# Second attention of a perceiver block on one core: GpSimd masks the last 1280 of each head's 4096 weights

### What is the reference?

```python
Q = (x_text @ Wq).reshape(Bb, Tt, H, DH)                  # 256 tokens, H = 4, DH = 32
K = (x_vision @ Wk).reshape(Bb, Gg, H, DH)                # 4096 context rows
scores = jnp.einsum('bthd,bghd->bhtg', Q, K) / np.sqrt(DH).astype(np.float32)
scores = jnp.where(vision_mask[:, None, None, :], scores, -jnp.inf)
topv, topi = jax.lax.top_k(scores, K_TOP)                 # K_TOP = 32
probs = jax.nn.softmax(topv, axis=-1)
attn = jnp.zeros_like(scores).at[bi, hi, ti, topi].set(probs)
attn_mean = attn.mean(axis=1)
V = x_vision @ Wv
c_t = jnp.einsum('btg,bgd->btd', attn_mean, V)
```

### What was edited?

In rounds 0 to 6 VectorE masks only the first 2816 weights (`DVE_COLS`), without the sum. GpSimd masks the other 1280 in two operations: a comparison of the scores with the 32nd greatest, written over the scores, and a product with the weights. The softmax sum now comes from the 32 kept scores: ScalarE takes their exponential (`top_e`), and VectorE sums it (`share`). ScalarE's scaling waits for both masks. In round 6 ScalarE scales and GpSimd adds the back half of the 4096, and VectorE takes the front half; `weigh_top(6)` now stands inside `find(7)`, after 24 of its 32 pieces. Round 7 is masked by VectorE alone, in eight pieces of 512 that alternate with their additions into `AM`, and its exponential is taken in eight pieces. Round 1's search waits for its scores piece by piece.

```diff
--- before.py
+++ after.py
@@ -224,6 +224,7 @@
         AMT = wqkv[:, :, 0:4 * P].rearrange("p n (u t) -> p n u t", u=4)
         m8 = sb("m8", [P, 2, 32], F32, big)
+        top_e = sb("top_e", [P, 2, 32], F32, big)
         big.close()
         moe = ExitStack()
         Gh = sb("Gh", [P, 8, T], F32, moe)
@@ -247,6 +248,7 @@
         moe.close()
         bank = lambda b: PS[:, b, :]
+        DVE_COLS, BACK = slice(0, 2816), slice(M // 2, M)
         at = lambda *tags: {tag: n + 1 for n, tag in enumerate(tags)}
         LN = at("ln0", "ln1", "ln2", "ln3", "xin", "ln4", "nout", "ln5", "ln6")
@@ -1054,6 +1056,7 @@
                     act.wait_ge(S("A_full"), CH * n + c + 1)
                     if c == 0 and n >= 3:
                         act.wait_ge(S("top_weighed"), n - 2)
+                        act.wait_ge(S("rest_weighed"), n - 2)
                     nc.scalar.activation(Asc[:, n % 3, c * 512:(c + 1) * 512], bank(c % 4), ACT.Copy, scale=32 ** -0.5)\
                         .then_inc(S("A_copied"), 1)
@@ -1063,14 +1066,17 @@
             for n in range(8):
                 t, h = divmod(n, 4)
                 act.wait_ge(S("top_found"), n + 1)
-                nc.scalar.activation(EB[:, n % 2, :], Asc[:, n % 3, :], ACT.Exp, bias=small[:, 64 + n % 2:65 + n % 2])\
-                    .then_inc(S("E_ready"), 1)
+                nc.scalar.activation(top_e[:, n % 2, :], m8[:, n % 2, :], ACT.Exp, bias=small[:, 64 + n % 2:65 + n % 2])\
+                    .then_inc(S("top_exp"), 1)
+                for part in [slice(0, M)] if n < 7 else [slice(g * 512, (g + 1) * 512) for g in range(8)]:
+                    nc.scalar.activation(EB[:, n % 2, part], Asc[:, n % 3, part], ACT.Exp,
+                                         bias=small[:, 64 + n % 2:65 + n % 2]).then_inc(S("E_ready"), 1)
                 if n + 2 < 8:
                     keep_scores(n + 2)
-                if n >= 6:
+                if n == 7:
                     continue
                 act.wait_ge(S("r_ready"), n + 1)
-                act.wait_ge(S("r_ready"), n + 1)
+                act.wait_ge(S("rest_weighed"), n + 1)
                 if h == 0:
                     if t == 1:
@@ -1079,7 +1085,8 @@
                     nc.scalar.activation(AM[:, :], EB[:, n % 2, :], ACT.Copy, scale=small[:, 66 + n % 2:67 + n % 2])\
                         .then_inc(S("E_scaled"), 1)
                 else:
-                    nc.scalar.activation(EB[:, n % 2, :], EB[:, n % 2, :], ACT.Copy, scale=small[:, 66 + n % 2:67 + n % 2])\
+                    part = BACK if n == 6 else slice(0, M)
+                    nc.scalar.activation(EB[:, n % 2, part], EB[:, n % 2, part], ACT.Copy, scale=small[:, 66 + n % 2:67 + n % 2])\
                         .then_inc(S("E_scaled"), 1)
             for g in range(8):
                 keep_turned(act, 1, g)
@@ -1238,11 +1245,19 @@
                     .then_inc(S("absmax_all"), 1)
                 pool.wait_ge(S("absmax_all"), n + 1)
-            for n in range(6):
+            for n in range(7):
                 t, h = divmod(n, 4)
+                pool.wait_ge(S("E_ready"), n + 1)
+                rest = slice(DVE_COLS.stop, M)
+                nc.gpsimd.tensor_scalar(Asc[:, n % 3, rest], Asc[:, n % 3, rest], m8[:, n % 2, TOP - 1:TOP], None,
+                                        ALU.is_ge).then_inc(S("rest_kept"), 1)
+                pool.wait_ge(S("rest_kept"), n + 1)
+                nc.gpsimd.tensor_tensor(EB[:, n % 2, rest], EB[:, n % 2, rest], Asc[:, n % 3, rest], ALU.mult)                    .then_inc(S("rest_weighed"), 1)
+                pool.wait_ge(S("rest_weighed"), n + 1)
                 pool.wait_ge(S("E_scaled"), n + 1)
+                part = BACK if n == 6 else slice(0, M)
                 if h > 0:
-                    nc.gpsimd.tensor_tensor(AM[:, :], AM[:, :], EB[:, n % 2, :], ALU.add).then_inc(S("E_added"), 1)
+                    nc.gpsimd.tensor_tensor(AM[:, part], AM[:, part], EB[:, n % 2, part], ALU.add).then_inc(S("E_added"), 1)
                     pool.wait_ge(S("E_added"), 3 * t + h)
                 if h == 3:
                     nc.gpsimd.sem_inc(S("AM_ready"), 1)
@@ -1567,12 +1582,16 @@
                 a, k8 = Asc[:, n % 3, :], m8[:, n % 2, :]
                 for c in range(M // PART):
-                    if n == 0 and c % (512 // PART) == 0:
-                        dve.wait_ge(S("A_copied"), c * PART // 512 + 1)
+                    if n < 2 and c % (512 // PART) == 0:
+                        dve.wait_ge(S("A_copied"), CH * n + c * PART // 512 + 1)
                     elif c == 0:
                         dve.wait_ge(S("A_copied"), CH * (n + 1))
+                    if n == 7 and c == 24:
+                        weigh_top(6)
                     last = nc.vector.max(cand[:, 8 * c:8 * c + 8], a[:, PART * c:PART * (c + 1)])
                 link(last)
+                if n >= 2:
+                    dve.wait_ge(S("rest_weighed"), n - 1)
                 for rnd in range(TOP // 8):
                     src, top = cand if rnd == 0 else cand_left, k8[:, 8 * rnd:8 * rnd + 8]
                     link(nc.vector.max(top, src))
@@ -1611,29 +1630,50 @@
             def weigh_top(n):
+                s = n % 2
+                dve.wait_ge(S("E_ready"), n + 1)
+                link(stt(EB[:, s, DVE_COLS], Asc[:, n % 3, DVE_COLS], m8[:, s, TOP - 1:TOP], EB[:, s, DVE_COLS],
+                         ALU.is_ge, ALU.mult))
+                nc.vector.sem_inc(S("top_weighed"), 1)
+                share(n)
+
+            def share(n):
+
                 t, s = n // 4, n % 2
-                dve.wait_ge(S("E_ready"), n + 1)
-                link(stt(EB[:, s, :], Asc[:, n % 3, :], m8[:, s, TOP - 1:TOP], EB[:, s, :], ALU.is_ge, ALU.mult,
-                         accum_out=small[:, 68 + s:69 + s]))
-                nc.vector.sem_inc(S("top_weighed"), 1)
+                dve.wait_ge(S("top_exp"), n + 1)
+                link(nc.vector.tensor_reduce(small[:, 68 + s:69 + s], top_e[:, s, :], AX, ALU.add))
                 link(nc.vector.reciprocal(small[:, 68 + s:69 + s], small[:, 68 + s:69 + s]))
                 ts(small[:, 66 + s:67 + s], small[:, 68 + s:69 + s], 0.25, tmask[:, t:t + 1], ALU.mult, ALU.mult)\
                     .then_inc(S("r_ready"), 1)
             for n in range(8):
                 find(n)
-                if n >= 1:
+                if 1 <= n < 7:
                     weigh_top(n - 1)
                 settle(n)
             dve.wait_ge(S("r_ready"), 7)
             dve.wait_ge(S("E_added"), 4)
-            link(stt(AM[:, :], EB[:, 0, :], small[:, 66:67], AM[:, :], ALU.mult, ALU.add))
-            weigh_top(7)
+            front = slice(0, BACK.start)
+            link(stt(AM[:, front], EB[:, 0, front], small[:, 66:67], AM[:, front], ALU.mult, ALU.add))
+            share(7)
             dve.wait_ge(S("r_ready"), 8)
+            groups = [slice(g * 512, (g + 1) * 512) for g in range(8)]
+
+            def weigh_last(g):
+                dve.wait_ge(S("E_ready"), 8 + g)
+                stt(EB[:, 1, groups[g]], Asc[:, 1, groups[g]], m8[:, 1, TOP - 1:TOP], EB[:, 1, groups[g]],
+                    ALU.is_ge, ALU.mult).then_inc(S("last_weighed"), 1)
+
+            weigh_last(0)
             for g in range(8):
-                ks = slice(g * 512, (g + 1) * 512)
-                stt(AM[:, ks], EB[:, 1, ks], small[:, 67:68], AM[:, ks], ALU.mult, ALU.add).then_inc(S("AM_ready"), 1)
+                if g + 1 < 8:
+                    weigh_last(g + 1)
+                dve.wait_ge(S("last_weighed"), g + 1)
+                if groups[g].start == BACK.start:
+                    dve.wait_ge(S("E_added"), 5)
+                stt(AM[:, groups[g]], EB[:, 1, groups[g]], small[:, 67:68], AM[:, groups[g]], ALU.mult, ALU.add)\
+                    .then_inc(S("AM_ready"), 1)
             dve.wait_ge(S("film_in"), 16 * 18)
```

### Where does the old version spend its time?

How to read it: one execution, slowest core, us unless ns; L and a number is a source line. 1 busy time by engine, 2 the same in 40 slices (tenths; PEclk the granted TensorE clock), 3 DMA queues, 4 the chain that set the end, 5 groups by cost and what they waited for, 6 DMA issues and landing times.

```text
span 805.0 us, 10463 instructions
## 1 busy us (share of the span) xinstructions
PE 598.2 (74%) x3609; PEld 415.2 (52%) x3614; DVE 522.4 (65%) x1003; ACT 367.1 (46%) x627; POOL 227.8 (28%) x165
## 2 busy tenths in 40 slices
PE   3968899999998995694424695755904947479997
PEld 1447666666665662382312332323604636369997
DVE  1674378887777752389734479999588261356776
ACT  2412366666555664022212475665633203256664
POOL 3000000699800000250810000444040000059996
PEclk9989899999999998697655698887965989569999
DMA  7979106547465321703240000000000594000000
GB/s 191 153 86 139 18 12 77 66 57 89 58 79 67 94 77 41 256 15 99 82 139 18 1 0 0 1 1 0 1 0 0 195 421 193 0 2 1 2 1 15
DMA packets 33571, 55.25 MB, mean 69 GB/s; under 512 B 13128, under 2 KB 28232, under 8 KB 31312
## 3 DMA queue, kind: packets, MB, share of 16 engines
q1 hardware_dynamic: 33456, 54.56, 31.0%
q10 hardware_dynamic: 64, 0.03, 0.0%
HBM read 38.55 MB, written 1.31 MB: 50 GB/s over the span
## 4 chain that ended last, share of the span: by engine, by line
DVE 28%; PE 16%; issue 5%; ACT 4%; POOL 3%; DVEq 0%; ACTq 0%; POOLq 0%
DVE y L1574 5%; DVE EB L1616 4%; POOL prod L1228 3%; PE PS L808 3%; PE PS L819 2%; DVE euc L1738 2%; DVE h_part L1722 2%; DVE hw L1739 2%; ACT h_part L996 2%; PE PS L905 1%; DVE euc L1737 1%; PE PS L676 1%; DVE m L1578 1%; DVE zT L1580 1%; PE PS L865 1%
## 5 line engine op out<-in xcount | busy, mean ns | idle before, releaser
L1363 DVE TENSOR_REDUCE mxp<-PS 128x1 f32<-128x1024 f32 x128 | 151.2, 1219 | 45.8 <-PE PS L570 45.3
L987 ACT ACTIVATE prob<-PS 128x512 f32<-128x512 f32 x256 | 139.0, 595 | 78.2 <-PE PS L578 77.6
L578 PE MATMUL PS<-qst,kst 128*128 128x256 f32 x512 | 92.6, 301 | 10.9 <-DMA qst<-rows 8.0
L578 PEld LDWEIGHTS PS<-qst,kst 128*128 128x128 f32 x512 | 74.7, 189 | 47.6 <-ACT prob L987 30.8
L570 PE MATMUL PS<-kst,qst 128*128 128x512 f32 x256 | 76.8, 418 | 9.4 <-DVE k_lo L1306 7.2
L1245 POOL TENSOR_TENSOR AM<-AM,EB 128x4096 f32<-128x4096 f32 x4 | 35.4, 8854 | 126.2 <-ACT EB L1082 126.2
L595 PE MATMUL PS<-prob,vst 128*17 128x256 f32 x1024 | 68.1, 384 | 0.9 <-ACT prob L987 0.9
L905 PE MATMUL PS<-z_part,gu_part 128*128 128x256 f32 x432 | 63.0, 299 | 5.6 <-POOL gu_part L1255 5.6
L905 PEld LDWEIGHTS PS<-z_part,gu_part 128*128 128x128 f32 x432 | 57.3, 202 | 6.5 <-issue 6.0
L1574 DVE MAX8 y<-Asc 128x8 f32<-128x128 f32 x256 | 50.9, 276 | 8.4 <-ACT Asc L1057 8.4
L570 PEld LDWEIGHTS PS<-kst,qst 128*128 128x128 f32 x256 | 43.8, 192 | 21.0 <-issue 11.1
(11 more groups left out here) (334 smaller groups left out, 1091.1 us busy)
## 6 DMA issues: line engine op xcount, KB each, us to landing
kst<-k_hi SPq DMA_DIRECT2D x32, 256.0 KB, 6.6
gup<-in_gupT_dram SPq DMA_DIRECT2D x4, 2048.0 KB, 24.0
kst<-k_lo SPq DMA_DIRECT2D x16, 256.0 KB, 8.4
down<-in_downT_dram SPq DMA_DIRECT2D x4, 1024.0 KB, 26.0
ctxn<-in_ctx_dram SPq DMA_DIRECT2D x1, 3072.0 KB, 12.0
ctxT<-in_ctxT_dram SPq DMA_DIRECT2D x4, 512.0 KB, 5.7
opart<-ostage SPq DMA_DIRECT2D x128, 16.0 KB, 2.1
ctxT<-in_ctxT_dram SPq DMA_DIRECT2D x1, 2048.0 KB, 11.8
```

The source lines that it names most:

```text
L578: last = nc.tensor.matmul(bank(4 + j % 2)[:, u * T:(u + 1) * T], kst[:, h // 2 % STACKS, (2 * j + u) * P:(2 * j + u + 1) * P], qst[:, h % ...
L987: nc.scalar.activation(prob[:, i % BUFS, :], bank(4 + i % 2), ACT.Exp, scale=HD ** -0.5)\
L1363: nc.vector.reduce_max(mxp[:, n, s:s + 1], PS[:, 2 * (s % 2):2 * (s % 2) + 2, :].rearrange("p a b -> p (a b)"), AX).then_inc(S("s_free"), 1)
```

### How fast was the old version?

| | |
|---|---|
| median of 3 runs | 809.29 us |
| profiled execution, its own time | 807.04 us |
| its span in the trace | 805.0 us |
| VectorE busy | 522.4 us (65%) |
| GpSimd busy | 227.8 us (28%) |
| L1616 VectorE, mask and sum of 128x4096 | x8, mean 4485 ns |
| L1066 ScalarE, exponential of 128x4096 | x8, mean 3698 ns |
| L1245 GpSimd, addition of 128x4096 | x4, mean 8854 ns |
| idle of VectorE just before L1616 | 8.1 us over the eight, 7.8 of it for ScalarE's L1066 |

### Faster or slower?

The edit cost 2.7% of the run time.

The kernel takes 830.49 us (median of 4 runs, 828.93 to 831.53) against 809.23 us before: 21.3 us more, a ratio of 1.027 with a 95% interval of 1.0254 to 1.0285. The profiled span is 829.1 us.

The account below looks back on a forecast made before the run. It took the stage to be bound by a loop through GpSimd, VectorE and ScalarE, 18.2 us a round growing to some 20.8. The terms 8 + 2.5 - 0.6 + 3 gave some 13 us more: 822 us, between 814 and 830.

Parts of the forecast that it names:

- The limit: In the stage's loop: it is bound through three engines, with count, mask, small steps, scaling and addition in series, 18.2 us a round.
- The mutual exclusion: Between GpSimd's and VectorE's operations of such kinds: they don't overlap, while the MAX8 searches run beside GpSimd.
- thin signs: VectorE operations ending just after GpSimd's: the count 0.29 us after the addition, and 736.43 against 736.14 in the experts' stage.
- the price of the comparison: GpSimd's comparison of 1280 columns: about 1.5 us if it goes at the pace of the copy, 0.4 for 256.
- the round's sum: One loop round: mask less 1.4 us, sum of 32 0.4, product 2.95, comparison 1.5; round grows to some 20.8 us.
- Its 2.6: Growth of one loop round, given as 1.05 + 1.5 with hand-overs: 2.6 us more.
- the sum: Whole kernel: 8 + 2.5 - 0.6 + 3, some 13 us more.
- rounds 2 to 4: Three rounds of the loop that pay the 2.6 us growth each, 8 us together.
- round 5: Loop round where ScalarE's copies hide part of the growth: it pays about 2.5 us.
- the first rounds: Rounds before round 2: they give back 0.6 us.
- The tail: Rounds 6 and 7: mask and 4.4 us half addition on GpSimd against an earlier TensorE start; put at 3 us longer.
- The forecast's other side: GpSimd's masks run beside VectorE's: rounds lose up to 1 us, pipelined end saves about 5, some 799 us; faster: 0.07.

### Why the forecast had the direction and missed the size

The main cause of the slowdown is the split of the mask itself. With VectorE masking all 4096 again and everything else as changed, the kernel takes 810.65 us instead of 830.49; so 19.8 of the 21.3 us come from handing 1280 columns to GpSimd. The rest of the change costs 1.8 us by that run (ratio 1.0024, 1.0004 to 1.0044, to the kernel before, which took 808.83 beside it and 809.23 beside the changed kernel; hence the two add up to a little more than 21.3).

**The limit was read rightly.** The stage runs in a loop: GpSimd adds a head into AM, VectorE masks the next, ScalarE scales it, GpSimd adds it. The forecast said that GpSimd's masking can only begin when its addition is over, and it must end before the scaling, so it lands on that loop. After the change the chain of the profile goes from addition to comparison to product to scaling, and the period, from one addition to the next, went from 18.18 to 21.70 us.

**The mutual exclusion was read rightly for the product, from thin signs.** The forecast took it from two waits. One was a 0.5 us operation of VectorE that lasted until 0.29 us after GpSimd's addition had ended; the other, in the experts' stage, was 0.52 us long where the shortest of its line took 0.42. Between product and mask it held both ways. GpSimd's product of 1280 columns took 2.89 us with VectorE only at its searches and 5.15 behind VectorE's mask; with that mask left out it took 2.90 again, the period fell to 19.44 us and the kernel to 808.94. With GpSimd's comparison left out the product came first, and VectorE's mask took 5.66 us instead of 3.15. The Trainium skill, "SBUF — State Buffer", section "Who interferes with whom", states that a VectorE instruction with two SBUF inputs contends with a GpSimd instruction that reads SBUF, that this is an exclusive lock, and that the order of issue decides who blocks. By that rule GpSimd's comparison should be held up where VectorE was first, and the trace agrees: 6.44 us instead of 3.52. In the other order it agrees only in part: with the comparison first, some 0.7 of the mask's 3.15 us ran beside it.

**The step that failed is the price of the comparison.** It was put at about 1.5 us for 1280 columns, at the pace of a copy (0.4 us for 256); scaled plainly that copy gives 2.0. The comparison takes 3.53 us with VectorE only at its searches, longer than the product of two tensors (2.89, forecast 2.95), and 1.90 us for 640 columns: 2.5 ns for each further column, where VectorE's mask, two operations in one pass, takes 1.0 (4.49 us for 4096 against 3.15 for 2816). The Trainium skill, "GPSIMD Engine Reference", section "Engine selection", calls one-input operations on GpSimd roughly line-rate; this comparison is not, and the measurement decides. With the comparison left out the kernel takes 816.08 us, 14.4 less than as changed.

**The rest of the round's sum.** The terms that the forecast names for a round, GpSimd's product 2.95, its comparison 1.5, the sum of the 32 kept scores 0.4, less 1.4 of VectorE's mask, add up to 3.45 us and not to 2.6. Its 2.6 comes out only if VectorE's small steps run beside GpSimd's product, which it does not say; in the trace they do, from the mask's end at 525.58 on, while the product lasts until 528.33. Measured were 3.5 us a round. The comparison cost 2.0 more than forecast, but only 0.9 of it came through, because VectorE's count of 0.3 us and 0.7 of its mask were done beside the comparison, which the forecast had put in series, and the product's end came some 0.2 us sooner behind the mask. The direction was right because product and comparison, even at the forecast's prices, cost more than the 1.4 us that VectorE's mask gives back.

**What the sum became.** For rounds 2 to 4 it had 8 us and 10.6 were measured. For round 5 it had 2.5 and 4.3 were measured: there the comparison stood behind VectorE's mask, in full, so its missing 2 us had nothing to hide behind. For the first rounds it had a gain of 0.6, and they lost 0.9. In round 0 GpSimd's product held up VectorE's count (1.71 us where 0.48 is usual), and in round 1 it came just behind VectorE's mask:

```profile
500.73 3.15 DVE L1635 SCALAR_TENSOR_TENSOR EB<-Asc,m,EB 128x2816 f32<-128x2816 f32 x1
500.85 5.78 POOL L1255 TENSOR_TENSOR EB<-EB,Asc 128x1280 f32<-128x1280 f32 x1
```

The tail was put at 3 and measured 2.75, less 0.4 in the last context product; as the forecast did not add the 3 up from terms, that it came out is in part luck. With VectorE masking everything the same stretch still took 1.7 us more than before, so the new order of the end costs time without any part of GpSimd in the mask. Two terms were not in the sum: 2.5 us in the first tile's context product, and 0.65 ahead of the first maximum. Together 21.3 against 13. The 0.65 is a difference of two: the stage began 0.8 us earlier in the trace after, and TensorE's first scores took 1.4 us longer, at a granted clock of 0.52 in their first 6.0 us against 0.70 in the first 5.0 before. The edit touches nothing there, and its cause stays open.

**The 2.5 us are TensorE's clock.** The context product of the first tile took 14.3 us at a granted clock of 0.80 on average, against 11.8 at 1.00 before:

```profile
core 0: us, PE busy (x) PEld busy (x) DVE busy (x) ACT busy (x) POOL busy (x), PEclk, DMA share, GB/s
...
559.70:571.50 11.80, 11.18 (x76) 11.05 (x77) 10.11 (x46) 4.42 (x8) 0.00 (x0) 1.00 0.01 2
```
```profile
571.90:586.20 14.30, 13.71 (x77) 13.51 (x78) 9.15 (x41) 4.44 (x8) 0.00 (x0) 0.80 0.00 1
```

(By windows, the kernel before and the kernel after.) TensorE did the same work. Ahead of it it had sat idle for 5.8 us, waiting for GpSimd's product through ScalarE, where before it was 2.5. The first eight matmuls behind that idle time, in the kernel before, with GpSimd masking 640, with no comparison, with no mask of VectorE, and as changed:

```profile
560.32 1.57 PE L808 MATMUL PS<-ctxn,wqkv 128*128 128x192 f32 x8 [2.47 <-ACT wqkv L971]
...
559.93 1.57 PE L810 MATMUL PS<-ctxn,wqkv 128*128 128x192 f32 x8 [2.65 <-ACT wqkv L973]
...
563.48 2.83 PE L810 MATMUL PS<-ctxn,wqkv 128*128 128x192 f32 x8 [3.74 <-ACT wqkv L973]
...
561.60 2.93 PE L810 MATMUL PS<-ctxn,wqkv 128*128 128x192 f32 x8 [3.87 <-ACT wqkv L973]
...
572.49 2.93 PE L810 MATMUL PS<-ctxn,wqkv 128*128 128x192 f32 x8 [5.77 <-ACT wqkv L973]
```

The number in brackets is the idle time. In the three kernels with the longer ones the granted clock was 0.50 to 0.52 for these matmuls, the lower of its two levels (1.2 of 2.4 GHz), and the whole context product took 13.5, 13.4 and 14.3 us; with the shorter ones it was 11.9, also with VectorE masking everything (idle for 2.35 us). So the low clock went with the longer idle time in all six traces. That the one brought the other is read from this and from the order of events; no run changed the idle time alone.

**The forecast's other side was too kind.** It said that masks running side by side would give some 799 us. With VectorE's mask left out, so that nothing held GpSimd up, the kernel still took 808.94 us and the loop 19.44 us: GpSimd's two operations, 6.4 us, are longer than the 5.5 us between addition and scaling that they were to shorten. Nor did the end in pieces save the 5 us that this side counted on: with VectorE masking everything, the stretch from round 5's addition to the first finished piece of AM took 27.3 us where it had been 25.6.

### What carries over to other kernels?

Before a part of an operation is moved to an idle engine, look at when that engine is free in the loop and not at its share: GpSimd was 28% busy, but its next 6.4 us could only stand between its own two additions. Where the two engines' operations exclude each other, the part that is moved does not run beside the part that stays: here 1280 columns saved 1.3 us of VectorE and put 3.5 us on every period. Price an operation on GpSimd from the same operation at a size near it. A copy is no measure of a comparison, and not even the two-tensor product (2.89 us) was an upper bound of it (3.53).

### What was not expected of the hardware?

- GpSimd's comparison against a value per partition takes 3.53 us for 128x1280 and 1.90 for 128x640 in float32, more than its two-tensor product (2.89 and 1.54).
- The exclusion leaks under a comparison that was taken up first. Next to the 640-column comparison VectorE's mask got about 1.3 us of its 3.82 done before the comparison's recorded end, next to the 1280-column one about 0.7 of 3.15, and next to a product or an addition only 0.2. Spans on GpSimd are rough in the profile, and how the comparison gives way was not tried; it stays open. It is one part of why the first 640 columns cost 3.9 us and the next 640 15.9; another is TensorE's clock, which stayed at full speed in the first tile's context product with 640 columns (11.9 us) and not with 1280 (14.3).
- An engine that the chain of the profile does not name can still set its length. In the changed kernel VectorE's mask stands on no step of the chain in rounds 2 to 4, yet leaving its seven masks out saved 21.5 us (808.94 against 830.49). The kernel without them was no faster than the one before the change (808.83 beside it), because GpSimd's comparison and product had taken their place in the loop.
